# Low and high parts of the probabilities ahead of normalise and exponentials, W 64 bytes further on, norms and residuals elsewhere in the order

## The chip, the cores and the metric

The kernel runs on one core of a Trainium2 chip. The metric is the time of one execution on the device in microseconds. Each engine (TensorE, called PE in the profile; VectorE, DVE; ScalarE, ACT; GpSimd, POOL; SyncE, SP, which only issues DMAs) runs its own list of instructions in order, and the lists meet at semaphores: an instruction adds to one, another waits until it has a value.

## The reference

The input x is 4 batches of 512 tokens by 512 values. A first block adds to x a layer norm of x plus a vector for each batch. The second is a transformer block whose shift, scale and gate come from a condition vector:

```
ada = cond @ ada_w + ada_b                     # shift1, scale1, gate1, shift2, scale2, gate2
x1  = ln(x) * (1 + scale1) + shift1
q, k, v = split(x1 @ qkv_w + qkv_b)            # 16 heads of 128
p   = softmax(q @ k.T * 128**-0.5)             # 512 x 512 for each batch and head
x   = x + gate1 * ((p @ v) @ out_w + out_b)
x2  = ln(x) * (1 + scale2) + shift2
x   = x + gate2 * (gelu(x2 @ ffn_w1 + ffn_b1) @ ffn_w2 + ffn_b2)    # 512 -> 2048 -> 512
```

## The kernel before

Each matrix product is made of three on float32r operands: every operand is kept as a high part and a low part (the rest), and high x high, high x low and low x high are summed in PSUM. One matmul has a stationary operand of 128 x 128 and a moving one of 128 x 512. So a product over 512 is 12 matmuls, and each tile that feeds a product needs two instructions beside it, one that makes the high part and one that subtracts it.

**Tiling.** Attention is 64 heads in a row, n = 0 to 63: four groups g of four heads, in each group the four batches b, in each batch the group's four heads. `pe_order` (line 54) writes TensorE's order out by hand, in tiles:

- X: transposes of the normalised x into xT, 16 for a batch (stage 0 ahead of attention, stage 1 ahead of the MLP)
- K, Q: one head's keys and queries; W is stationary, xT moving (12 matmuls each)
- S: scores, four tiles of 3 matmuls, both operands from QK
- D: probabilities times V, four quarters of 3 matmuls, which together are the tile O; V is stationary, probT moving
- V, Y: values of a batch's four heads (xT stationary, W moving), and attention's output product (O stationary, W moving), four tiles of 12 each; they stand behind every fourth head, V of the batch at hand and Y of the batch before
- H, Z: the MLP in 16 units u (four batches in each of four column groups): H has W stationary and xT moving, Z has the hidden tile stationary and W moving. The hidden tile of unit 0 lies in W, those of the others in probT or V.

A head n is worked as K(n), Q(n), D(n-4), S(n): LAG = 4, so D comes four heads behind its scores. Between them lies the way of the probabilities, in quarters t or j:

- VectorE takes the max of each S tile, ScalarE the exponential with the row sum (line 847), VectorE the reciprocal ("inv"), GpSimd multiplies ("normalise", line 705), VectorE transposes blocks of 32 in place ("turn", line 1057).
- SP stores the head to p_mid (`send_out`, line 427) when all four turns are done, and loads it turned as rawT (`bring_back`, line 434), a quarter as soon as that quarter's low part of the head before is done. In its loop for head n SP issues send_out(n-1), then what `others(n)` has for that head, then bring_back(n-2).
- ScalarE casts rawT to the high part ("cut", line 854), GpSimd subtracts it ("low_part", line 710), and D takes both.

**The order of the others.** ScalarE and VectorE run along the list of tiles as TensorE ends them, and after a tile the extras that `ACT_EXTRA` and `DVE_EXTRA` (lines 129 to 167) hang on it. These are cuts for ScalarE; inv, turn and the norm steps for VectorE: stage 0's "sum" (x plus the batch's vector, with its moments), "aff" and "mom" (first layer norm and the moments for the second), "hat0" (the normalised x that X transposes), and at the end "res" (attention's residual, with moments) and "hat1". GpSimd's order is its loop over the heads (lines 716 to 769): in head n it runs, for each quarter, a low part of head n-3 and a normalise of head n; around that it splits weights into high and low parts in W (`split_pieces`, two or three instructions each for four pieces), takes inverse standard deviations, adds beta to acc (`add_beta`) and adds x to the residual (`add_xx`):

```
for t in range(TT):
    if n >= LAG:
        low_part(n - LAG + 1, t)
    ...
    normalise(n, t)
```

PSUM has four banks for S and H (ps_s) and four that all other tiles take in turn (ps_m); a tile waits until the fourth tile before it has been read (`NEED`, line 122).

**Memory.** Tensors in SBUF are allocated in the order of lines 189 to 239, one behind the other, each from a multiple of 32 bytes. By that list acc begins at byte 640 of a partition, W at 33408 (261 x 128), xT at 131008 (1023 x 128 + 64), and V, probT, O and QK a multiple of 8192 behind xT. acc holds x, then attention's sum, then the output; raw takes weights as loaded, and also the normalised x of batches 1 to 3 and x brought back; rawT takes the turned probabilities, and x of batch 3.

Of the kernel before, what the change touches and what calls it, by code (L numbers as in the profile page):

```python
# [11 lines left out]
P = 128  # L12
B = 4
S = 512
# [110 lines left out]
def put(extra, tile, *items):  # L125
    extra.setdefault(tile, []).extend(items)
# [3 lines left out]
for _n in range(NH):  # L130
    _d = ("O", _n - 1)
    if _n == 0:
        put(ACT_EXTRA, ("S", LAG - 1, 3), *[("cut", 0, j) for j in range(TT)])
    elif _n + LAG - 1 < NH:
        put(ACT_EXTRA, _d, ("cut", _n, 0), ("cut", _n, 1))
        put(ACT_EXTRA, ("S", _n + LAG - 1, 0), ("cut", _n, 2))
        put(ACT_EXTRA, ("S", _n + LAG - 1, 1), ("cut", _n, 3))
    else:
        put(ACT_EXTRA, _d, *[("cut", _n, j) for j in range(TT)])
    _next = clump_tiles(_n)[1][:2] if clump(_n) else (("K", _n + 1), ("Q", _n + 1))  # L140
    put(DVE_EXTRA, ("S", _n, 2), ("inv", _n, 0))
    put(DVE_EXTRA, ("S", _n, 3), ("inv", _n, 1), ("turn", _n, 0), ("inv", _n, 2))
    put(DVE_EXTRA, _next[0], ("inv", _n, 3), ("turn", _n, 1), ("turn", _n, 2))
    put(DVE_EXTRA, _next[1], ("turn", _n, 3))
# [10 lines left out]
for _b in (2, 3):  # L155
    _n = HG * _b
    _y, _v = clump_tiles(_n - 1)
    put_stage0(_b, [("O", _n - 8)] * 2 + [("O", _n - 7)] * 2, [("O", _n - 6), ("O", _n - 5), _v[0], _v[1]],
               [_v[2], _v[2], _v[3], _v[3]])
RES_AT = [clump_tiles(NH - 9)[0], clump_tiles(NH - 5)[0], [("O", NH - 4), ("H", 0, 1), ("O", NH - 3), ("H", 0, 3)],  # L160
          [("Y", G - 1, B - 1, i) for i in range(TT)]]
HAT1_AT = [[("O", NH - 10)] * 2 + [("O", NH - 9)] * 2, [("V", G - 1, B - 1, i) for i in range(TT)],
           [("Z", 0, 2)] * 2 + [("Z", 0, 3)] * 2, [("H", 2, i) for i in range(TT)]]
# [6 lines left out]
def build(nc, x, cond, rms_w, Wk, Wo, gamma, beta, ada_w, ada_b, qkv_w, qkv_b, out_w, out_b,  # L170
          ffn_w1, ffn_b1, ffn_w2, ffn_b2, out):
    ctx = ExitStack()
    with ctx:
# [15 lines left out]
        acc = sb("acc", [P, B * TT, D])  # L189
        W = sb("W", [P, 4, 2, 4, 512], F32R)  # L190
# [7 lines left out]
        neg_max = sb("neg_max", [P, TT])  # L198
        row_sum = sb("row_sum", [P, TT])
# [410 lines left out]
        def _(pool):  # L610
# [87 lines left out]
            for i in range(TT):  # L698
                nc.gpsimd.tensor_tensor(raw[:, i, :], acc[:, TT + i, :], proj[:, :], ALU.add).then_inc(pool_sum, 1)
            split_pieces(MO, MO, 3, src=raw2)  # L700
# [15 lines left out]
            for n in range(NH):  # L716
                g, b, h = head(n)
                m = n % SLOTS
                if n == 0:
                    inverse_std(2)  # L720
                    add_beta(1)
# [4 lines left out]
                if n in (7, 11):  # L726
                    add_beta(b + 1, range(3, 4))
                if n == NH - 1:
                    used("Q", n)
                    split_pieces(MQ, FFN_AT[0][0], R_MLP)  # L730
                for t in range(TT):
                    if n >= LAG:
                        low_part(n - LAG + 1, t)
                    if m == 15 and g < G - 1 and t < 2:
                        used("K", n - 1 + t)
                        split_pieces(MK, MK, 4 * g + 4, range(2 + t, 3 + t))
                    normalise(n, t)
# [14 lines left out]
                if n == LAG - 1:  # L752
                    for j in range(TT):
                        low_part(0, j)
                if n in (5, 9):
                    inverse_std(2 * (b + 1))
                    add_beta(b + 1, range(1))
                if n in (6, 10):
                    add_beta(b + 1, range(1, 3))
# [7 lines left out]
                if n == NH - 1:  # L767
                    used("V", G - 1, B - 1, TT - 1)
                    split_pieces(MO, FFN_AT[0][1], R_MLP + 1)
# [536 lines left out]
```

## Time and profile before

Three runs: 1602.43, 1602.66 (median) and 1602.71 us. The profiled execution took 1602.59 us, of which the span from the first to the last instruction is 1600.8 us; TensorE's granted clock was 0.978 of full speed on the mean.

| | busy, us | share | instructions |
|---|---|---|---|
| PE, matmuls | 1511.1 | 94% | 6414 |
| PE, weight loads (beside them) | 1195.4 | 75% | 6414 |
| DVE | 905.5 | 57% | 1581 |
| POOL | 762.8 | 48% | 795 |
| ACT | 566.2 | 35% | 1166 |

By stretches of the span TensorE's busy share and granted clock are: to 140 us (first block, weights, first heads) 74% and 0.91; 140 to 320 us (heads 4 to 11) 86% and 0.93; 320 to 1080 us 100% and 1.00; 1080 to 1226 us (last heads, start of the MLP) 88% and 0.94; from there on 98% and 0.99. How to read it: matmuls overlap, so a row of several has a length that holds the last one's tail, and the distance from one row's start to the next is the better measure. In brackets behind a row stands the engine's idle time ahead of it and what ended it. Idle time of an engine costs only where TensorE waits for it in the end.

### The profile page before, as it was taken

The page shows a single profiled execution, that of the slowest core. Times are in us where ns is not written, and L with a number is a line of the kernel's source. Part 1 is how long each engine was busy: PE and PEld are TensorE (multiplying, and loading weights), DVE is VectorE, ACT ScalarE, POOL GpSimd, SP SyncE. Part 2 cuts the span into 40 slices and gives each one's busy share as a digit, 9 for nine tenths or more (in the row PEclk, how much of TensorE's full clock was granted, in tenths as well). Part 3 has the DMA queues.
Part 4 walks back from the last instruction along what each step waited for, and adds up shares of the span by engine and source line. Part 5 has one row for each costly group of instructions (what it writes and reads, how often), then busy time and mean ns, then how long its engine had stood idle before and what let it go on. Part 6 is the DMA issues. An engine that isn't in the chain of part 4 may idle for free.

```text
span 1600.8 us, 17872 instructions
## 1 busy us (share of the span) xinstructions
PE 1511.1 (94%) x6414; PEld 1195.4 (75%) x6414; DVE 905.5 (57%) x1581; ACT 566.2 (35%) x1166; POOL 762.8 (48%) x795
## 2 busy tenths in 40 slices
PE   4797888899999999999999999999987999999998
PEld 2276676788888888878888888887865778888886
DVE  5667767764645646546465464677735644333355
ACT  1034434353533635436354362543732221111110
POOL 2833635476744638647354783753764204222000
PEclk9899999999999999999999999999998999999999
DMA  8435755585846648566384774857566376223233
GB/s 322 150 106 163 210 174 132 153 256 166 234 129 172 171 138 242 152 192 176 108 236 135 214 197 132 228 138 206 165 200 207 110 227 242 97 92 128 106 125 99
DMA packets 218378, 273.32 MB, mean 171 GB/s; under 512 B 12705, under 2 KB 143841, under 8 KB 215209
## 3 DMA queue, kind: packets, MB, share of 16 engines
q1 hardware_dynamic: 218288, 272.17, 57.3%
q8 instruction: 51, 0.84, 0.2%
q14 instruction: 39, 0.31, 0.1%
HBM read 175.60 MB, written 96.53 MB: 170 GB/s over the span
## 4 chain that ended last, share of the span: by engine, by line
PE 74%; DVE 11%; POOL 7%; DMA 3%; ACT 2%; SPq 2%; issue 2%; DVEq 0%; POOLq 0%
PE ps_m L1168 55%; PE ps_s L1168 18%; POOL probT L710 3%; POOL prob L705 2%; DVE neg_max L1047 1%; DVE stats L935 1%; DVE acc L969 1%; DVE raw L883 1%; POOL W L648 1%; DMA raw<-x_mid 1%; DVE raw L966 1%; SPq L409 1%; PE ps_m L1176 1%; DMA rawT<-p_mid 1%; DMA raw<-in_L_cond_ffn_w 1%
## 5 line engine op out<-in xcount | busy, mean ns | idle before, releaser
L710 POOL TENSOR_TENSOR probT<-rawT,probT 128x512 fp32r<-128x512 f32 x256 | 333.8, 1306 | 351.1 <-ACT probT L854 349.9
L1168 PE MATMUL ps_m<-xT,W 128*128 128x512 f32 x1536 | 364.5, 393 | 0.3 <-DVE xT L1004 0.3
L1168 PEld LDWEIGHTS ps_m<-xT,W 128*128 128x128 f32 x1536 | 289.3, 189 | 65.1 <-DVE xT L1004 1.3
L705 POOL TENSOR_SCALAR prob<-prob,row_inv 128x512 f32<-128x512 f32 x256 | 178.5, 698 | 89.9 <-DVE row_inv L1052 89.2
L1057 DVE STREAM_TRANSPOSE prob<-prob 128x512 f32<-128x512 f32 x256 | 179.4, 702 | 71.3 <-POOL prob L705 68.8
L1168 PE MATMUL ps_m<-probT,V 128*128 128x512 f32 x768 | 196.9, 402 | 22.7 <-POOL probT L710 21.8
L847 ACT ACTIVATE prob<-ps_s,neg_max 128x512 f32<-128x512 f32 x256 | 175.1, 690 | 77.6 <-DVE neg_max L1047 77.6
L1168 PE MATMUL ps_s<-QK 128*128 128x512 f32 x768 | 190.5, 398 | 3.2 <-DVE QK L1006 3.2
L1168 PEld LDWEIGHTS ps_m<-probT,V 128*128 128x128 f32 x768 | 145.3, 193 | 63.4 <-POOL probT L710 24.4
L1168 PE MATMUL ps_m<-W,O 128*128 128x512 f32 x768 | 187.1, 401 | 5.4 <-DVE V L1004 5.4
L1168 PE MATMUL ps_m<-W,xT 128*128 128x512 f32 x768 | 182.3, 395 | 1.2 <-POOL W L648 1.2
L806 ACT ACTIVATE QK<-ps_m,cols 128x512 fp32r<-128x512 f32 x128 | 87.4, 693 | 265.5 <-PE ps_m L1168 265.5
L1168 PE MATMUL ps_s<-xT,W 128*128 128x512 f32 x768 | 179.8, 394 | 0.0
L1168 PEld LDWEIGHTS ps_m<-W,O 128*128 128x128 f32 x768 | 146.4, 191 | 42.1 <-DVE V L1004 6.5
L1168 PEld LDWEIGHTS ps_s<-QK 128*128 128x128 f32 x768 | 147.5, 193 | 35.9 <-DVE QK L1006 4.5
L1168 PEld LDWEIGHTS ps_m<-W,xT 128*128 128x128 f32 x768 | 143.6, 187 | 37.3 <-issue 2.4
L1168 PEld LDWEIGHTS ps_s<-xT,W 128*128 128x128 f32 x768 | 144.5, 188 | 32.7
L1006 DVE SCALAR_TENSOR_TENSOR QK<-ps_m,cols,QK 128x512 fp32r<-128x512 f32 x128 | 95.5, 746 | 119.9 <-ACT QK L806 119.9
L1047 DVE TENSOR_REDUCE neg_max<-ps_s 128x1 f32<-128x512 f32 x256 | 162.2, 678 | 0.2
L854 ACT CAST probT<-rawT 128x512 fp32r<-128x512 f32 x256 | 150.8, 614 | 18.5 <-DMA rawT<-p_mid 18.1
L646 POOL TENSOR_SCALAR W<-raw 128x512 fp32r<-128x512 f32 x96 | 62.5, 651 | 169.7 <-DMA raw<-in_L_cond_ffn_w 147.2
L863 ACT ACTIVATE prob<-ps_s,cols 128x512 f32<-128x512 f32 x64 | 43.9, 688 | 269.2 <-PE ps_s L1168 269.2
(136 smaller groups left out, 1325.3 us busy)
## 6 DMA issues: line engine op xcount, KB each, us to landing
p_mid<-prob SPq DMA_DIRECT2D x256, 256.0 KB, 4.3
rawT<-p_mid SPq DMA_DIRECT2D x256, 256.0 KB, 3.9
xT<-xT_mid SPq DMA_DIRECT2D x96, 512.0 KB, 6.0
xT_mid<-xT SPq DMA_DIRECT2D x8, 2048.0 KB, 7.4
raw<-in_L_cond_qkv_w SPq DMA_DIRECT2D x12, 1024.0 KB, 5.8
raw<-in_L_cond_ffn_w SPq DMA_DIRECT2D x8, 1024.0 KB, 8.5
acc<-in_x SPq DMA_DIRECT2D x4, 1024.0 KB, 8.5
ada_raw<-in_L_cond_ada_w SPq DMA_DIRECT2D x4, 1024.0 KB, 10.9
```

The lines of the kernel that those rows point to most:

```text
L409: sp.dma_start(acc[:, TT * b + i, :], bcast(row, P)).then_inc(acc_init[b], 16)
L646: nc.gpsimd.tensor_scalar(hi, src, 1.0, 1.0, ALU.mult, ALU.mult).then_inc(w_hi, 1)
L705: nc.gpsimd.tensor_scalar(prob_tile(n, t), prob_tile(n, t), row_inv[:, t:t + 1], 1.0, ALU.mult, ALU.mult).then_inc(norm_done, 1)
L710: nc.gpsimd.tensor_tensor(probT[:, LO, j, :], rawT[:, j, :], f(probT[:, HI, j, :]), ALU.subtract).then_inc(c_lo, 1)
L806: nc.scalar.activation(dst, bank, ACT.Identity, bias=bias).then_inc(hi_done, 1)
L847: nc.scalar.activation(prob_tile(n, t), by_block(ps_s[:, t, :]), ACT.Exp, bias=neg_max[:, t:t + 1], accum_out=row_sum[:, t:t + 1]).then_in ...
L854: nc.scalar.copy(probT[:, HI, j, :], rawT[:, j, :]).then_inc(c_hi, 1)
L863: nc.scalar.activation(x4[:, j, :], four[j], ACT.Gelu, bias=cols[:, 3 * H + 4 * (n // B) + j:3 * H + 4 * (n // B) + j + 1]) \
L1006: v.scalar_tensor_tensor(out=dst, in0=bank, scalar=bias, in1=f(hi_part), op0=ALU.add, op1=ALU.subtract).then_inc(m_free, 1)
L1047: v.tensor_reduce(neg_max[:, t:t + 1], ps_s[:, t, :], axis=AX_X, op=ALU.max, negate=True).then_inc(max_done, 1)
L1057: v.transpose(prob_tile(n, t), prob_tile(n, t)).then_inc(turned, 1)
L1168: last = mm(out_ap, stationary(a, k), moving(c, k), start=(k == 0 and n == 0), stop=(k == last_k - 1 and n == len(PAIRS) - 1))
```

## The change

- ScalarE: all four cuts of head n stand behind O of head n-1 (those of head 0 behind Q of head 3), ahead of the next S tiles' exponentials. Before, two of them stood behind the exponentials of the first two S tiles, and those of head 0 behind the last S tile of head 3.
- GpSimd: in each head the four low parts first, then the four normalises. Those of head 0 come in head 3, ahead of its normalises; before, behind them. The splits of the MLP's first weights in head 63 stand behind its normalises. beta of batch 1 is added ahead of the split of MO's first weights, not at head 0; beta of batches 2 and 3 in two steps of two tiles, behind heads 5 and 6 (9 and 10).
- VectorE: the turns stand one place later: the first behind K of the next head (or the first V tile), the other three behind Q (or the second V tile). aff, mom and hat0 of batches 2 and 3 come up to one tile earlier. The residuals of batch 2 stand behind O of heads 62 and 63 and two Z tiles (before: O of heads 60 and 61 and two H tiles), those of batch 3 behind X of batch 2 (before: in the Y tiles), hat1 of batch 2 behind the last H tile of unit 1 and the first Y tile.
- Memory: neg_max and row_sum (16 bytes a partition each, 32 in the list) are allocated ahead of W. W, raw, prob, wide, proj, ident, cols and ada_cols so begin 64 bytes further on (W at 33472); acc, row_inv and all behind it stay.

```diff
--- before.py
+++ after.py
@@ -128,20 +128,12 @@
 
 ACT_EXTRA, DVE_EXTRA = {}, {}
 for _n in range(NH):
-    _d = ("O", _n - 1)
-    if _n == 0:
-        put(ACT_EXTRA, ("S", LAG - 1, 3), *[("cut", 0, j) for j in range(TT)])
-    elif _n + LAG - 1 < NH:
-        put(ACT_EXTRA, _d, ("cut", _n, 0), ("cut", _n, 1))
-        put(ACT_EXTRA, ("S", _n + LAG - 1, 0), ("cut", _n, 2))
-        put(ACT_EXTRA, ("S", _n + LAG - 1, 1), ("cut", _n, 3))
-    else:
-        put(ACT_EXTRA, _d, *[("cut", _n, j) for j in range(TT)])
+    put(ACT_EXTRA, ("Q", LAG - 1) if _n == 0 else ("O", _n - 1), *[("cut", _n, j) for j in range(TT)])
     _next = clump_tiles(_n)[1][:2] if clump(_n) else (("K", _n + 1), ("Q", _n + 1))
     put(DVE_EXTRA, ("S", _n, 2), ("inv", _n, 0))
-    put(DVE_EXTRA, ("S", _n, 3), ("inv", _n, 1), ("turn", _n, 0), ("inv", _n, 2))
-    put(DVE_EXTRA, _next[0], ("inv", _n, 3), ("turn", _n, 1), ("turn", _n, 2))
-    put(DVE_EXTRA, _next[1], ("turn", _n, 3))
+    put(DVE_EXTRA, ("S", _n, 3), ("inv", _n, 1), ("inv", _n, 2))
+    put(DVE_EXTRA, _next[0], ("inv", _n, 3), ("turn", _n, 0))
+    put(DVE_EXTRA, _next[1], ("turn", _n, 1), ("turn", _n, 2), ("turn", _n, 3))
 
 
 def put_stage0(b, sums, affs, hats):
@@ -155,12 +147,12 @@
 for _b in (2, 3):
     _n = HG * _b
     _y, _v = clump_tiles(_n - 1)
-    put_stage0(_b, [("O", _n - 8)] * 2 + [("O", _n - 7)] * 2, [("O", _n - 6), ("O", _n - 5), _v[0], _v[1]],
-               [_v[2], _v[2], _v[3], _v[3]])
-RES_AT = [clump_tiles(NH - 9)[0], clump_tiles(NH - 5)[0], [("O", NH - 4), ("H", 0, 1), ("O", NH - 3), ("H", 0, 3)],
-          [("Y", G - 1, B - 1, i) for i in range(TT)]]
+    put_stage0(_b, [("O", _n - 8)] * 2 + [("O", _n - 7)] * 2, [("O", _n - 6)] * 2 + [("O", _n - 5), _v[0]],
+               [_v[1], _v[1], _v[2], _v[2]])
+RES_AT = [clump_tiles(NH - 9)[0], clump_tiles(NH - 5)[0], [("O", NH - 2), ("Z", 0, 1), ("O", NH - 1), ("Z", 0, 3)],
+          [("X", 1, 2, KT - 1)] * TT]
 HAT1_AT = [[("O", NH - 10)] * 2 + [("O", NH - 9)] * 2, [("V", G - 1, B - 1, i) for i in range(TT)],
-           [("Z", 0, 2)] * 2 + [("Z", 0, 3)] * 2, [("H", 2, i) for i in range(TT)]]
+           [("H", 1, 3)] * 2 + [("Y", G - 1, B - 1, 0)] * 2, [("H", 2, i) for i in range(TT)]]
 for _b in range(B):
     for _i in range(TT):
         put(DVE_EXTRA, RES_AT[_b][_i], ("res", _b, _i))
@@ -187,6 +179,8 @@
 
 
         acc = sb("acc", [P, B * TT, D])
+        neg_max = sb("neg_max", [P, TT])
+        row_sum = sb("row_sum", [P, TT])
         W = sb("W", [P, 4, 2, 4, 512], F32R)
         raw = sb("raw", [P, 4, 512])
         prob = sb("prob", [P, 2, TT * S])
@@ -195,8 +189,6 @@
         ident = sb("ident", [P, P])
         cols = sb("cols", [P, 64])
         ada_cols = sb("ada_cols", [P, 4, KT, B])
-        neg_max = sb("neg_max", [P, TT])
-        row_sum = sb("row_sum", [P, TT])
         row_inv = sb("row_inv", [P, TT])
         stats = sb("stats", [P, TT, 6])
         mean_var = sb("mean_var", [P, TT, 2])
@@ -697,6 +689,7 @@
             pool.wait_ge(proj_loaded, 16)
             for i in range(TT):
                 nc.gpsimd.tensor_tensor(raw[:, i, :], acc[:, TT + i, :], proj[:, :], ALU.add).then_inc(pool_sum, 1)
+            add_beta(1)
             split_pieces(MO, MO, 3, src=raw2)
 
             def normalise(n, t):
@@ -718,19 +711,14 @@
                 m = n % SLOTS
                 if n == 0:
                     inverse_std(2)
-                    add_beta(1)
                 if m == 3 and g:
                     split_pieces(MV, MV, 4 * g + 2, range(3, 4))
                 if m == 7 and g:
                     split_pieces(MO, MO, 4 * g + 3, range(3, 4))
-                if n in (7, 11):
-                    add_beta(b + 1, range(3, 4))
-                if n == NH - 1:
-                    used("Q", n)
-                    split_pieces(MQ, FFN_AT[0][0], R_MLP)
                 for t in range(TT):
-                    if n >= LAG:
+                    if n >= LAG - 1:
                         low_part(n - LAG + 1, t)
+                for t in range(TT):
                     if m == 15 and g < G - 1 and t < 2:
                         used("K", n - 1 + t)
                         split_pieces(MK, MK, 4 * g + 4, range(2 + t, 3 + t))
@@ -749,14 +737,11 @@
                     split_pieces(MO, MO, 4 * g + 3, range(m - 4, m - 3))
                 if n == 1:
                     inverse_std(3)
-                if n == LAG - 1:
-                    for j in range(TT):
-                        low_part(0, j)
                 if n in (5, 9):
                     inverse_std(2 * (b + 1))
-                    add_beta(b + 1, range(1))
+                    add_beta(b + 1, range(2))
                 if n in (6, 10):
-                    add_beta(b + 1, range(1, 3))
+                    add_beta(b + 1, range(2, 4))
                 if n in (7, 11):
                     inverse_std(2 * (b + 1) + 1)
                 if n in (NH - 8, NH - 4):
@@ -765,6 +750,8 @@
                 if n in (NH - 7, NH - 3):
                     add_xx((n - NH + 7) // 4, range(2, 4))
                 if n == NH - 1:
+                    used("Q", n)
+                    split_pieces(MQ, FFN_AT[0][0], R_MLP)
                     used("V", G - 1, B - 1, TT - 1)
                     split_pieces(MO, FFN_AT[0][1], R_MLP + 1)
             for n in range(NH - LAG + 1, NH):
```

## Rows read from the trace of the kernel before

**Rows 1.** Page, part 4: the last chain, shares of the span by engine.
```profile
PE 74%; DVE 11%; POOL 7%; DMA 3%; ACT 2%; SPq 2%; issue 2%; DVEq 0%; POOLq 0%
```

**Rows 2.** Waits from 140 to 320 us: engine, line, what ended them; us, times, longest.
```profile
PE ps_m L1168 <- POOL probT L710: 16.8, 15, 4.5
PE ps_m L1176 <- DVE raw L988: 8.1, 2, 4.0
ACT probT L854 <- DMA rawT<-p_mid: 5.4, 2, 4.6
```

**Rows 3.** Timeline, passage to MLP: start, length, instruction, count, idle before and its releaser.
```profile
1177.47 13.42 PE L1168 MATMUL ps_m<-W,O 128*128 128x512 f32 x48 [5.36 <-DVE V L1004]
...
1211.19 0.69 DVE L979 TENSOR_TENSOR acc<-acc,wide 128x512 f32<-128x512 f32 x1 [13.13 <-DMA raw<-x_mid]
...
1226.49 7.20 PE L1168 MATMUL ps_m<-W 128*128 128x512 f32 x24 [6.76 <-issue]
...
1268.90 5.86 PE L1168 MATMUL ps_m<-W,V 128*128 128x512 f32 x24 [2.31 <-DVE xT L1004]
```

**Rows 4.** Timeline of PE, two heads and Y in the dense stretch.
```profile
504.40 11.36 PE L1168 MATMUL ps_m<-W,O 128*128 128x512 f32 x48
515.60 5.76 PE L1168 MATMUL ps_m<-xT,W 128*128 128x512 f32 x24
521.20 2.90 PE L1168 MATMUL ps_m<-probT,V 128*128 128x512 f32 x12
523.94 2.88 PE L1168 MATMUL ps_s<-QK 128*128 128x512 f32 x12
526.66 5.66 PE L1168 MATMUL ps_m<-xT,W 128*128 128x512 f32 x24
```

**Rows 5.** Timeline of PE in the MLP, Z and H.
```profile
1236.29 5.62 PE L1168 MATMUL ps_m<-W 128*128 128x512 f32 x24
1241.74 11.17 PE L1168 MATMUL ps_s<-xT,W 128*128 128x512 f32 x48
...
1338.48 11.36 PE L1168 MATMUL ps_s<-xT,W 128*128 128x512 f32 x48
1349.68 11.36 PE L1168 MATMUL ps_m<-W,probT 128*128 128x512 f32 x48
```

**Rows 6.** PE groups, 320 to 1080 us: count, busy us, mean ns, idle before.
```profile
L1168 PE MATMUL ps_m<-xT,W 128*128 128x512 f32 x1116 | 264.1, 392 | 0.0
...
L1168 PE MATMUL ps_m<-W,xT 128*128 128x512 f32 x528 | 125.2, 395 | 1.2 <-POOL W L648 1.2
```

**Rows 7.** Timeline of POOL, the start of attention.
```profile
99.05 0.19 POOL L665 TENSOR_SCALAR rstd<-mean_var 128x4 f32<-128x4 f32 x1 [14.22 <-DVE mean_var L936]
...
100.32 5.04 POOL L675 TENSOR_TENSOR acc<-acc,wide 128x512 f32<-128x512 f32 x4
```

**Rows 8.** Timeline of PE, K and Q of heads 8, 9 and 10.
```profile
231.83 5.67 PE L1168 MATMUL ps_m<-xT,W 128*128 128x512 f32 x24
...
242.78 5.66 PE L1168 MATMUL ps_m<-xT,W 128*128 128x512 f32 x24
...
257.42 5.66 PE L1168 MATMUL ps_m<-xT,W 128*128 128x512 f32 x24
```

**Rows 9.** Page, part 5: the low parts on POOL.
```profile
L710 POOL TENSOR_TENSOR probT<-rawT,probT 128x512 fp32r<-128x512 f32 x256 | 333.8, 1306 | 351.1 <-ACT probT L854 349.9
```

**Rows 10.** Windows, 320 to 1080 us: busy us of PE, PEld, DVE, ACT, POOL; clock, DMA.
```profile
320.00:1080.00 760.00, 758.82 (x3300) 618.48 (x3299) 427.94 (x798) 341.92 (x739) 462.99 (x483) 1.00 0.64 180
```

**Rows 11.** Chain of waits in head 9: start, length, piece.
```profile
241.65 1.73 DVE raw L959
...
244.36 0.70 DVE raw L959
```

**Rows 12.** Timeline of SP and ACT in the dense stretch.
```profile
539.24 5.44 SPq L440 DMA_DIRECT2D rawT<-p_mid  x4
...
549.97 0.61 ACT L854 CAST probT<-rawT 128x512 fp32r<-128x512 f32 x1
```

## Prediction

> **What bounds the kernel now.** I read the chain of waits first. It runs 74% of the span on TensorE and 7% on GpSimd [rows 1], so I ask where TensorE waits and where it works slowly. Next come the waits by stretch and TensorE's timeline. Before 320 us TensorE waits for GpSimd's low parts, 16.8 us in 15 waits, and twice for the normalised x, 8.1 us [rows 2]. From 320 to 1160 us it all but follows itself: K and Q, D, S of head after head, no gap between the rows. From 1160 to 1270 us the passage from attention to MLP holds it up, for V, for the hidden tiles, for xT [rows 3]. After that it is dense again.
>
> In the dense stretches one thing is odd: products of one shape don't take one time. A row's length holds some 0.16 us of tail, so start to start is better. S takes 523.94 to 526.66, 2.72 us for 12, which is 226.7 ns each; D 2.74 us for 12; Y 504.40 to 515.60, 11.20 us for 48, which is 233.3 ns; K and Q (the row less its tail) 5.60 and 5.50 us for 24 [rows 4]. In the MLP, less the tail, Z takes 11.20 us for 48, but Z of unit 0, whose hidden tile lies in W, 5.46 us for 24, 227.5 ns; H takes 11.01 or 11.20 us for 48 [rows 5]. By the allocation list W starts on a multiple of 128 bytes; xT, V, probT, O and QK start 64 bytes off one. The quick products (S, D, Z of unit 0) have both operands on the same side, the slow ones (V, Y, other Z, K, Q, H) mix. Shape, type and width of the moving operand are the same in all.
>
> **The change part by part.**
>
> *W moved by 64 bytes.* It puts W where the others are, 64 bytes off a multiple of 128. If the side is what counts, all products come to 226.7 ns. From 320 to 1080 us V and Y are 2 x 528 [rows 6], at 6.6 ns less: 7.0 us. K and Q are 1116; with one head of a batch's four at 5.60 us and three at 5.50 [rows 4], they take 230 ns on the mean, 3.3 ns too many: 3.7 us. In the MLP Z of units 1 to 15 are 720, at 6.6 ns 4.8 us; the 768 of H lose between 2.7 and 6.6 ns [rows 5], nearer the lower, which more of its units have: at 4 ns 3 us. From 1080 to 1270 us I count 0.5 us, since waits decide there, and before 320 us nothing. Sum 19 us. Bounds: nothing (rival A), and 23 us, with all of H at 6.6 ns and the first stretch too. TensorE is the bound in both dense stretches, so the sum comes off the end.
>
> The Trainium skill says in "SBUF — State Buffer", section "Who interferes with whom", that TensorE has two read ports and never waits on another engine. By that rule the place of an operand would not matter and this term would be 0 us. The trace disagrees as far as it goes, with 233.3 against 226.7 ns for one shape [rows 4]; no row here shows W at its new place.
>
> *beta of batch 1 added earlier.* Its four adds, 5.04 us, stand straight ahead of the first normalise, and GpSimd had been idle 14.22 us before [rows 7]. Now they stand ahead of the split of MO, and both fit into that idle time with 9 us to spare. The first normalise comes 5 us earlier. VectorE is late next: batch 1's norm steps now follow its turns without a gap, and I let 1.5 us reach K of head 4. Low part 0 moves from behind normalise 3 to ahead of it, so it lies under K and Q of head 4, and the longest wait for low parts, 4.5 us [rows 2], goes. Together 6 us; bounds 2 (VectorE takes the first back and half of the second stays) and 9 (all 5 and 4.5 come).
>
> *Low parts and their casts first, turns later, norms earlier.* In the first stretch a step with norm work takes 14.64 us (242.78 to 257.42), the one before it, without waits at D, 10.95 [rows 8]. There each low part stands behind a normalise, and that behind the reciprocal, the max and VectorE's norm steps. With the low parts first D needs behind O only four casts, 2.4 us at 0.61 [rows 12], and four low parts, 5.2 us at 1.31 [rows 9]; S, K and Q, 8.2 us [rows 4], cover that. VectorE is late next. It is busy 428 us in the dense stretch [rows 10] of 46.5 heads, 9.2 us a head, of which V's and Y's 88 tiles at about 0.7 us are 1.3. To the other 7.9 us come two sums with moments: one takes 2.71 us, of which 1.03 us is a sum slowed from 0.70 to 1.73 beside a low part [rows 11], so 1.7 us alone. That makes 11.3 us of work. It will not run without idle time (K's high part comes behind the exponentials, and both sums now stand beside low parts), so I take 12.9, midway to 14.64. Some 1.7 of 3.7 us a step then comes. Heads 5 and 6 gain less, since rawT of head 2 is late in any case, behind the 2 MB store of xT and four loads into acc on the DMA queues (ScalarE's 5.4 us [rows 2]); all four casts now hold the exponentials until it lands. The norms of batches 2 and 3 come one V tile earlier, and nothing of GpSimd's holds their turns there, so the hats are done before the transposes are due and most of the 8.1 us [rows 2] goes. Of 12.3 (16.8 less 4.5) and 8.1, 20.4 us, I take 14. Bounds 0 (rival B) and 22.
>
> In the dense stretch this costs nothing as long as rawT is there in time: GpSimd's eight instructions of a head end when they did, the last turn stands behind two more turns and so about 1 us later, and the store of prob and the loads of rawT in SP's queue behind it; but these loads waited for the low parts, which no longer have normalises between them.
>
> *End of attention.* GpSimd splits the MLP's first weights ahead of head 63's low and normalise; VectorE's turns wait for that, V's low part stands behind them, Y waits 5.36 us and then runs 13.42 instead of 11.36 us [rows 3, 4]. With the split behind the normalises, 7.4 us go. Late next is the chain that the split frees: raw, the next weights, x brought back, rawT of heads 62 and 63. The split ends some 3 us later, but the weight load behind it waited in SP's queue for low parts that now come some 10 us earlier, so I take this chain to move with TensorE. Batch 2's residuals no longer hold VectorE for 13.13 us, which is what kept the hidden tiles and Z of unit 0 back (6.76 us idle) [rows 3]; as D of head 63 waits for its rawT right behind, I count none of that: bounds -4 and +6. Batch 3's residuals behind X's low parts take away 2.31 us before Z of unit 1 [rows 3]. Sum 10 us; bounds 5 and 16.
>
> Together 19 + 6 + 14 + 10 = 49 us. The profiled execution took 1602.59 us, the median of the runs is 1602.66: **1554 us**.
>
> **The rivals.**
>
> *A: the place does nothing.* TensorE's two reads don't meet, and the 233.3 ns has another cause that goes with W. For it: H has two lengths with its operands on the same sides [rows 5], so the side is not all. Against: Z of unit 0, slow in all other units, is quick where both operands lie in W. 30 us are left: 1573 us. This is what the skill's rule above would give.
>
> *B: the first stretch stays bound.* VectorE beside the low parts, and the late rawT ahead of the exponentials, take what the low parts give; the 14 us fall away: 1568 us. For it: 1.73 against 0.70 us [rows 11]. Against: VectorE's work adds up to less than the step.
>
> *C: slower.* With four casts ahead of the exponentials ScalarE needs all of rawT right behind O. In the dense stretch SP issues the four loads from 539.24 us on for 5.44 us, and the fourth cast ran at 549.97 [rows 12]; it now stands two exponentials earlier, near 548.3. If the fourth quarter lands later than that, the exponentials, the high parts of K and Q behind them and the next S wait, in each of the 52 heads of the dense part. It decides once it lands so late that Q's high part comes behind D. Against: the fourth cast's row has no wait in it, and the loads' own wait shrinks. At 1.5 us a head less the 49: 1632 us.
>
> **How the numbers follow.** The forecast has 0.55, its own range is 1542 to 1566; A 0.22, B 0.15, C 0.05, and 0.03 for more than the forecast's bounds. A and B together would be 1587. For 8 in 10 I take 1534 to 1584. About 0.2%, 3 us, is what a measurement of this kernel tells from no change. All but C are faster: 0.93; slower 0.05; the same 0.02.
>
> **What would show it.** Y and Z at 10.88 us for 48, K with Q at 5.44: the first term holds; at 11.20, A. In the first stretch D without waits for GpSimd and norm steps near 12.9 us: the new order holds; VectorE's work or ScalarE's wait for rawT in their place, B. No wait ahead of the last V's Y, and Z of unit 1 right behind X. Casts that wait for rawT between 320 and 1080 us would be C. Above 1584 us the prediction is wrong, and also if the gain comes while these rows stay as they are.

## The result, and the profile after

The changed kernel takes 1557.35 us (median of four runs, 1556.20 to 1559.24); the kernel before, run beside it, 1602.68. The ratio is 0.9713, 95% interval 0.9695 to 0.9731. The forecast was 1554 us, between 1534 and 1584. In the profiled executions the span went from 1600.8 to 1556.2 us. TensorE's tiles have the same order in both, so 44.6 us can be shared out by where each tile starts:

| from the start of | to the start of | before, us | after, us | difference | forecast |
|---|---|---|---|---|---|
| the span | K(0) | 80.62 | 80.38 | -0.2 | 0 |
| K(0) | K(13) | 246.75 | 226.22 | -20.5 | -20 |
| K(13) | K(56) | 719.34 | 707.20 | -12.1 | -10.7 |
| K(56) | H of unit 4 | 269.57 | 264.59 | -5.0 | -10.5 |
| H of unit 4 | Z of unit 15 | 267.58 | 261.12 | -6.5 | -7.8 |
| Z of unit 15 | the end | 16.92 | 16.70 | -0.2 | 0 |

The last row of the page's part 4 first (compare [rows 1]): TensorE's share of the chain rose from 74 to 80%, GpSimd's fell from 7 to 2%.

```profile
PE 80%; DVE 9%; DMA 3%; ACT 3%; POOL 2%; SPq 2%; issue 1%; DVEq 0%; POOLq 0%
```

TensorE's timeline in a dense stretch, Y, K with Q, D and S (start, length, instruction, count). Start to start Y takes 10.88 us for 48 and K with Q 5.44 for 24; 11.20 and 5.50 to 5.60 it was in [rows 4]. All four kinds now run at 226.7 ns.

```profile
480.68 11.04 PE L1155 MATMUL ps_m<-W,O 128*128 128x512 f32 x48
491.56 5.60 PE L1155 MATMUL ps_m<-xT,W 128*128 128x512 f32 x24
497.00 2.88 PE L1155 MATMUL ps_m<-probT,V 128*128 128x512 f32 x12
499.72 2.88 PE L1155 MATMUL ps_s<-QK 128*128 128x512 f32 x12
```

The groups of TensorE from 320 to 1080 us (count, busy us, mean ns, idle before): K, Q and V have a mean of 389 ns, where [rows 6] had 392 and 395. These ns hold some overlap, so only their difference is to be read.

```profile
L1155 PE MATMUL ps_m<-xT,W 128*128 128x512 f32 x1099 | 256.7, 389 | 0.0
...
L1155 PE MATMUL ps_m<-W,xT 128*128 128x512 f32 x576 | 132.5, 389 | 0.0
```

The window of that stretch and ScalarE's waits in it (waits: us, times, longest). TensorE is busy for all of its 760 us; ScalarE's cuts wait for rawT six times, and TensorE does not wait behind them.

```profile
320.00:1080.00 760.00, 760.00 (x3355) 629.30 (x3354) 435.49 (x824) 348.29 (x744) 465.87 (x488) 1.00 0.68 184
...
ACT probT L841 <- DMA rawT<-p_mid: 6.7, 6, 2.9
```

The waits from 140 to 320 us: TensorE's for low parts went from 16.8 us in 15 [rows 2] to 6.0 in 4, the wait at the normalised x is gone, and a wait for Q's low part, which VectorE makes, came in its place. ScalarE's wait for rawT grew from 5.4 to 11.5 us.

```profile
ACT probT L841 <- DMA rawT<-p_mid: 11.5, 3, 10.4
...
PE ps_s L1155 <- DVE QK L993: 8.0, 5, 3.7
...
PE ps_m L1155 <- POOL probT L703: 6.0, 4, 5.1
```

TensorE there: D of head 2 holds 5.07 of those 6.0 us, behind its late rawT. K(9) to K(10), a step with norm work, takes 11.93 us, 14.64 before [rows 8], and what is left in it is VectorE.

```profile
169.68 5.46 PE L1155 MATMUL ps_m<-probT,V 128*128 128x512 f32 x12 [5.07 <-POOL probT L703]
...
230.53 5.60 PE L1155 MATMUL ps_m<-xT,W 128*128 128x512 f32 x24
235.97 2.88 PE L1155 MATMUL ps_m<-probT,V 128*128 128x512 f32 x12
238.75 0.73 PE L1155 MATMUL ps_s<-QK 128*128 128x512 f32 x2
240.06 2.57 PE L1155 MATMUL ps_s<-QK 128*128 128x512 f32 x10 [0.58 <-DVE QK L993]
242.46 5.60 PE L1155 MATMUL ps_m<-xT,W 128*128 128x512 f32 x24
```

The passage to the MLP: Y of batch 2 follows the last V without a wait (5.36 us before), Z of unit 0 waits 0.69 us (6.76), Z of unit 1 0.88 (2.31) [rows 3]. Against that D of heads 62 and 63 wait 6.03 and 3.66 us for their low parts (3.63 and nothing before), and the transposes of batch 3 wait 6.86 us for the norm, a row that before does not have.

```profile
1135.30 11.05 PE L1155 MATMUL ps_m<-W,O 128*128 128x512 f32 x48
...
1172.81 4.76 PE L1155 MATMUL ps_m<-probT,V 128*128 128x512 f32 x12 [6.03 <-POOL probT L703]
1178.26 5.70 PE L1155 MATMUL ps_m<-W 128*128 128x512 f32 x24 [0.69 <-issue]
1187.29 1.62 PE L1155 MATMUL ps_m<-probT,V 128*128 128x512 f32 x3 [3.32 <-POOL probT L703]
1189.25 4.03 PE L1155 MATMUL ps_m<-probT,V 128*128 128x512 f32 x9 [0.34 <-POOL probT L703]
...
1223.13 5.74 PE L1155 MATMUL ps_m<-W,V 128*128 128x512 f32 x24 [0.88 <-DVE xT L991]
...
1252.05 3.65 PE L1163 MATMUL ps_m<-ident,acc 128*128 128x128 f32 x16 [6.86 <-DVE acc L975]
```

A wait costs more than its length here. When the kernel before began Y after 5.36 us of idle time, the granted clock was 0.50, the lower of its two levels (1.2 GHz); the first matmuls of that row stand 427 ns apart, and the clock is back at 1.00 from 1181.80 us on. Of the 2 us by which Y ran longer [rows 3] 1.7 are that. In the changed kernel the clock is 0.50 behind the wait of 6.86 us as well: the 16 transposes take 3.65 us, where batch 2's take 1.91. The windows on the start of both rows, before and after (the clock is the third number from the end):

```profile
1177.47:1180.00 2.53, 2.53 (x6) 2.04 (x7) 0.84 (x3) 0.00 (x0) 2.53 (x4) 0.50 0.40 113
```
```profile
1252.05:1254.00 1.95, 1.95 (x10) 1.95 (x11) 1.04 (x2) 0.79 (x2) 0.98 (x1) 0.50 0.81 330
```

### The profile page after: what moved, and what is told of

It is laid out like the page before. It is cut to its first block, busy times and chain, and to the rows that moved or that the text cites. A ratio compares the mean times of both kernels' runs of the same rounds, so it can differ in the third digit from the quotient of the medians.

```text
span 1556.2 us, 17869 instructions
## 1 busy us (share of the span) xinstructions
PE 1481.0 (95%) x6414; PEld 1192.5 (77%) x6414; DVE 906.1 (58%) x1581; ACT 572.1 (37%) x1166; POOL 769.7 (49%) x795
## 4 chain that ended last, share of the span: by engine, by line
PE 80%; DVE 9%; DMA 3%; ACT 3%; POOL 2%; SPq 2%; issue 1%; DVEq 0%; POOLq 0%
PE ps_m L1155 59%; PE ps_s L1155 19%; DMA rawT<-p_mid 3%; ACT prob L834 1%; DVE stats L922 1%; DVE prob L1044 1%; DVE raw L870 1%; PE ps_m L1163 1%; DVE acc L956 1%; DVE QK L993 1%; POOL W L640 1%; POOL probT L703 1%; DVE raw L953 0%; SPq L423 0%; PE ps_m L1118 0%
## 5 line engine op out<-in xcount | busy, mean ns | idle before, releaser
L1155 PE MATMUL ps_m<-xT,W 128*128 128x512 f32 x1536 | 359.5, 389 | 0.9 <-DVE xT L991 0.9
L1155 PE MATMUL ps_m<-probT,V 128*128 128x512 f32 x768 | 193.3, 401 | 17.4 <-POOL probT L703 16.5
L698 POOL TENSOR_SCALAR prob<-prob,row_inv 128x512 f32<-128x512 f32 x256 | 174.7, 705 | 31.4 <-DVE row_inv L1039 30.7
L1155 PEld LDWEIGHTS ps_s<-QK 128*128 128x128 f32 x768 | 146.5, 192 | 44.6 <-DVE QK L993 14.3
L1155 PE MATMUL ps_m<-W,O 128*128 128x512 f32 x768 | 177.8, 390 | 0.0
L1155 PE MATMUL ps_m<-W,xT 128*128 128x512 f32 x768 | 177.2, 389 | 0.0
L1044 DVE STREAM_TRANSPOSE prob<-prob 128x512 f32<-128x512 f32 x256 | 166.3, 687 | 17.6 <-POOL prob L698 16.4
L841 ACT CAST probT<-rawT 128x512 fp32r<-128x512 f32 x256 | 147.2, 621 | 38.7 <-DMA rawT<-p_mid 35.9
```

The source lines that it names most:

```text
L698: nc.gpsimd.tensor_scalar(prob_tile(n, t), prob_tile(n, t), row_inv[:, t:t + 1], 1.0, ALU.mult, ALU.mult).then_inc(norm_done, 1)
L841: nc.scalar.copy(probT[:, HI, j, :], rawT[:, j, :]).then_inc(c_hi, 1)
L1044: v.transpose(prob_tile(n, t), prob_tile(n, t)).then_inc(turned, 1)
L1155: last = mm(out_ap, stationary(a, k), moving(c, k), start=(k == 0 and n == 0), stop=(k == last_k - 1 and n == len(PAIRS) - 1))
```

## The experiments

Two questions: is it the place of W, and what about the place; and what does each move of the order give. In the first group ns are means from one matmul's start to the next within a tile (distances over 300 ns left out), worked out from all matmuls of the trace; counting them across tiles too moves a mean by up to 0.2 ns. "Distance" is xT's first byte less W's, by the allocation list; V, probT, O and QK lie a multiple of 8192 behind xT.

| kernel | W at | xT at | distance modulo 256 | V, Y, Z (units 1 to 15), ns | K, Q, ns | median, us | ratio to before (95%) |
|---|---|---|---|---|---|---|---|
| before | 33408 | 131008 | 64 | 233.3 | 229.7 | 1602.68 | |
| changed | 33472 | 131008 | 0 | 226.7 | 226.7 | 1557.35 | 0.9713 (0.9695 to 0.9731) |
| w_only | 33472 | 131008 | 0 | 226.8 | 226.8 | 1588.01 | 0.9892 (0.9868 to 0.9915) |
| others_to_w | 33408 | 130944 | 0 | 226.8 | 226.8 | 1586.48 | 0.9884 (0.9861 to 0.9906) |
| order_only | 33408 | 131008 | 64 | 233.3 | 229.9 | 1577.07 | 0.9825 (0.9800 to 0.9850) |
| w_by_32 | 33440 | 131008 | 32 | 233.4 | 233.1 | 1613.09 | 1.0054 (1.0036 to 1.0072) |
| w_by_192 | 33600 | 131008 | 128 | 233.1 | 232.9 | 1584.68 | 0.9871 (0.9856 to 0.9886) |
| w_by_320 | 33728 | 131008 | 0 | 226.7 | 226.7 | 1556.98 | 0.9703 (0.9687 to 0.9719) |

**w_only: the place of W alone.**

```diff
         acc = sb("acc", [P, B * TT, D])
+        neg_max = sb("neg_max", [P, TT])
+        row_sum = sb("row_sum", [P, TT])
         W = sb("W", [P, 4, 2, 4, 512], F32R)
...
-        neg_max = sb("neg_max", [P, TT])
-        row_sum = sb("row_sum", [P, TT])
```

> The kernel before with one edit of the change: neg_max and row_sum are allocated ahead of W, so W, raw, prob, wide, proj, ident, cols and ada_cols lie 64 bytes further on; every order is that of before. Theory (the two operands of a matmul on the same side of a multiple of 128 bytes run at 226.7 ns, on different sides slower): V, Y and Z of 12 come to 226.7 ns start to start, K, Q and H too, 12.4 us less from 320 to 1080 us and 6.5 to 8 after 1226, so 1581 to 1586 us. Rival (the place does nothing and the quicker rows of the changed kernel come from its order of the engines): V and Y stay at 233.3 ns and the time at 1602 us.

Its ratio to the kernel before is 17 us of 1602.7 (14 to 21); the median is 2 us above what was expected, in a group whose runs of the kernel before had a median of 1605.17. From TensorE's timeline Y takes 10.88 us start to start with nothing else of the change in place:

```profile
634.43 11.04 PE L1168 MATMUL ps_m<-W,O 128*128 128x512 f32 x48
645.31 5.60 PE L1168 MATMUL ps_m<-xT,W 128*128 128x512 f32 x24
```

K(13) to K(56) takes 709.36 us, 10.0 less than before, and H of unit 4 to Z of unit 15 261.12, the changed kernel's time. K(0) to K(13) takes 249.22, not less than before: there waits decide, as forecast.

**others_to_w: the other operands moved to W's side.**

```diff
-        neg_max = sb("neg_max", [P, TT])
-        row_sum = sb("row_sum", [P, TT])
         row_inv = sb("row_inv", [P, TT])
...
         rawT = sb("rawT", [P, TT, S])
+        neg_max = sb("neg_max", [P, TT])
+        row_sum = sb("row_sum", [P, TT])
```

> The kernel before with W, raw and prob left where they are, and neg_max and row_sum allocated last, behind rawT, so that xT, V, probT, O, QK and rawT (and row_inv, stats and the small ones ahead of xT) lie 64 bytes lower: W and the others are all on a multiple of 128 bytes. Theory of sides: all products at 226.7 ns as with W moved, 1581 to 1586 us. Rival (it is W's own place that counts, 64 bytes off being better): S and D stay quick or get slower, V, Y and Z stay at 233.3 ns, 1602 us or more. Rival (it is raw's or prob's place): 1602 us.

W, raw and prob stand where they were, and the gain is the same as with W moved. So it is neither W's own place nor raw's or prob's, but where the two operands of a matmul lie to one another.

**order_only: the change without the place.**

```diff
-        neg_max = sb("neg_max", [P, TT])
-        row_sum = sb("row_sum", [P, TT])
         W = sb("W", [P, 4, 2, 4, 512], F32R)
...
+        neg_max = sb("neg_max", [P, TT])
+        row_sum = sb("row_sum", [P, TT])
         row_inv = sb("row_inv", [P, TT])
```

> The changed kernel with neg_max and row_sum allocated where they were, behind ada_cols, so W is back on a multiple of 128 bytes; all its orders stay. Theory (place and order are separate gains that add up): V, Y and Z back at 233.3 ns, 1557.4 plus 19 to 20 us, so 1575 to 1579 us, and K of head 13 still some 20 us earlier than before. Rival (the place makes the order work, or the other way round): K of head 13 falls back by over 5 us, or the time stays under 1570 us.

28 us of the gain are the order's (ratio 0.9825), 17 the place's (0.9892); together 45, as measured: the two add up. K(13) starts at 307.19 us, 327.38 before.

**w_by_32 and w_by_192: how near is near enough.** In the first row_sum alone goes ahead of W of the kernel before; in the second the changed kernel gets 128 bytes more:

```diff
+        row_sum = sb("row_sum", [P, TT])
         W = sb("W", [P, 4, 2, 4, 512], F32R)
...
-        row_sum = sb("row_sum", [P, TT])
```
```diff
+        stats = sb("stats", [P, TT, 6])
+        mean_var = sb("mean_var", [P, TT, 2])
         W = sb("W", [P, 4, 2, 4, 512], F32R)
...
-        stats = sb("stats", [P, TT, 6])
-        mean_var = sb("mean_var", [P, TT, 2])
```

> The kernel before with row_sum alone allocated ahead of W: W, raw, prob and what lies between them and ada_cols move by 32 bytes, so W is 32 bytes behind a multiple of 128 and xT, V, probT, O and QK 64 behind. If the side is counted in whole 64 bytes, W stays on its side and the rows stay at 233.3 ns, 1602 us. If any difference of the two places modulo 128 costs, the same; if it costs by its size, some 230 ns, 1592 us; if 32 bytes cross a line of their own, rows above 233.3 ns and over 1605 us. I take 1602 us.

> The changed kernel with stats and mean_var (128 bytes in the list) allocated ahead of W as well: W at byte 33600, 128 bytes further than in the changed kernel, so it and xT have the same remainder modulo 128 and not the same modulo 256; all orders are the changed kernel's. Theory (the remainder modulo 128 counts): all products stay at 226.7 ns, 1556 to 1559 us. Rival (modulo 256, or the like): V, Y and Z above 230 ns, 1567 us or more.

Both went against what I took. With 32 bytes V, Y and Z stay slow and K and Q get slower too, 5.60 us for 24 in every head, so the kernel is slower than before. Timeline of w_by_32, Y and K with Q:

```profile
640.07 11.36 PE L1168 MATMUL ps_m<-W,O 128*128 128x512 f32 x48
651.27 5.76 PE L1168 MATMUL ps_m<-xT,W 128*128 128x512 f32 x24
```

And 128 bytes are not a whole turn: in w_by_192 W and xT have the same remainder modulo 128, and 25 to 27 us of the change's 45 are gone (by ratio and by medians). K with Q, then D, which has no W in it and stays quick but for a little:

```profile
631.34 5.76 PE L1155 MATMUL ps_m<-xT,W 128*128 128x512 f32 x24
636.94 2.92 PE L1155 MATMUL ps_m<-probT,V 128*128 128x512 f32 x12
```

**w_by_320: 256 bytes further.** row_inv, stats, mean_var, rstd, minus_half and the gap go ahead of W of the changed kernel:

```diff
+        row_inv = sb("row_inv", [P, TT])
...
+        sb("gap_before_x", [P, 4])
         W = sb("W", [P, 4, 2, 4, 512], F32R)
```

> The changed kernel with row_inv, stats, mean_var, rstd, minus_half and the gap (256 bytes in the list) allocated ahead of W as well: W at byte 33728, 256 bytes further than in the changed kernel; xT and the rest stay. W's distance to xT is then again a multiple of 256, as in the changed kernel, but an even one. Theory (the remainder modulo 256 counts): all products at 226.7 ns, 1556 to 1559 us. Rival (modulo 512 or 1024, or the one distance of the changed kernel): V, Y and Z at 233 ns, 1575 us or more.

Quick again, at a distance 256 bytes shorter than the changed kernel's, 380 x 256 bytes in place of 381 x 256:

```profile
633.86 5.60 PE L1155 MATMUL ps_m<-xT,W 128*128 128x512 f32 x24
639.30 2.88 PE L1155 MATMUL ps_m<-probT,V 128*128 128x512 f32 x12
```

So of the distances tried, the two that are multiples of 256 bytes (one of them at two places) are quick, and those with 32, 64 and 128 over are slow. Others were not tried.

**low_back: the order of the low parts undone.** Cuts, GpSimd's loop and the turns as before, the rest as changed:

```diff
-                for t in range(TT):
-                    if n >= LAG - 1:
-                        low_part(n - LAG + 1, t)
                 for t in range(TT):
+                    if n >= LAG:
+                        low_part(n - LAG + 1, t)
```

> The changed kernel with ScalarE's cuts, GpSimd's loop (low part and normalise in turns, low parts of head 0 behind head 3's normalises) and VectorE's turns as before; place of W, beta, norms, residuals and the split of MQ as changed. Theory (the low parts ahead of the normalises are what takes TensorE's waits at D away): some 4.5 us for head 0's and 8 for the others come back ahead of head 13, 1568 to 1572 us, with waits of TensorE for low parts near 15 us from 140 to 320 us. Rival (the norms' places did it, the order is hidden): under 1562 us.

1572.60 us (ratio 0.9797, 0.9782 to 0.9811), 0.6 above the expected bound. K(0) to K(13) takes 239.51 us, 13.3 more than in the changed kernel. Five kernels here have the changed order in this stretch and W at a quick distance (changed, w_by_320, mq_back, res3_back, both_ends), and they take from 226.22 to 228.09 us, so a difference under 2 us can't be told from none. Cuts, loop and turns were undone together; what each of them gives is not shown. TensorE's waits for low parts are back, 4.48 us ahead of D of head 0 and then one of about 0.95 ahead of each quarter. The waits line is of 140 to 320 us, the rows are of the timeline:

```profile
PE ps_m L1165 <- POOL probT L711: 19.8, 18, 4.5
```
```profile
144.73 4.83 PE L1165 MATMUL ps_m<-probT,V 128*128 128x512 f32 x12 [4.48 <-POOL probT L711]
...
161.31 0.97 PE L1165 MATMUL ps_m<-probT,V 128*128 128x512 f32 x3 [0.94 <-POOL probT L711]
163.22 0.96 PE L1165 MATMUL ps_m<-probT,V 128*128 128x512 f32 x3 [0.94 <-POOL probT L711]
```

**norms_back: aff, mom, hat0 and beta of batches 2 and 3 on the tiles of before.**

```diff
-    put_stage0(_b, [("O", _n - 8)] * 2 + [("O", _n - 7)] * 2, [("O", _n - 6)] * 2 + [("O", _n - 5), _v[0]],
-               [_v[1], _v[1], _v[2], _v[2]])
+    put_stage0(_b, [("O", _n - 8)] * 2 + [("O", _n - 7)] * 2, [("O", _n - 6), ("O", _n - 5), _v[0], _v[1]],
+               [_v[2], _v[2], _v[3], _v[3]])
```

> The changed kernel with aff, mom and hat0 of batches 2 and 3 on the tiles of before, and beta of batches 2 and 3 in the steps of before. Theory: the transposes X of batches 2 and 3 wait for the hats again, 5 to 8 us, 1562 to 1565 us, and D's waits stay away. Rival (VectorE's work sets the pace wherever it stands, or the low order alone let the hats be in time): 1556 to 1559 us, no wait at the transposes.

1561.44 us (0.9728, 0.9713 to 0.9742), 0.6 below the expected range; by the interval alone it can't be told from the changed kernel. The wait at the transposes is back, 9.1 us in two; K(0) to K(13) takes 230.13 us, 3.9 more than in the changed kernel. Nearly all of the other 5 us are made up by TensorE's waits for VectorE at S, 3.7 in place of 8.0 us: with the norms earlier VectorE is the late one there.

```profile
PE ps_m L1165 <- DVE raw L977: 9.1, 2, 4.5
PE ps_m L1157 <- POOL probT L703: 5.3, 1, 5.3
PE ps_s L1157 <- DVE QK L995: 3.7, 6, 0.9
```

**beta_back: beta of batch 1 at head 0.**

```diff
-            add_beta(1)
             split_pieces(MO, MO, 3, src=raw2)
...
                 if n == 0:
                     inverse_std(2)
+                    add_beta(1)
```

> The changed kernel with beta of batch 1 added at head 0, ahead of the first normalise, as before. The prediction's share of this move was 1.5 us, that of low part 0 4.5: theory, K of head 4 starts 1.5 to 4 us later than in the changed kernel, and what reaches the end is 0 to 3 us, 1557 to 1561 us. Rival (all 5 us of the four adds reach the end): 1562 us.

1559.55 us (0.9719, 0.9702 to 0.9735), which by itself can't be told from the changed kernel. In the trace K of head 4 starts 59.13 us after K of head 0, 2.3 us later than in the changed kernel (56.82), as expected. At K(13) it is 1.8 us (228.03), no more than kernels of one order differ by, so nothing is shown to reach the end.

**mq_back: the split of the MLP's first weights ahead of head 63's low parts and normalises.**

```diff
+                if n == NH - 1:
+                    used("Q", n)
+                    split_pieces(MQ, FFN_AT[0][0], R_MLP)
                 for t in range(TT):
                     if n >= LAG - 1:
...
-                    used("Q", n)
-                    split_pieces(MQ, FFN_AT[0][0], R_MLP)
                     used("V", G - 1, B - 1, TT - 1)
```

> The changed kernel with the split of the MLP's first weights again ahead of head 63's low parts and normalises. Theory: Y of batch 2 waits for the last V's low part again, 5 us, and runs some 2 us longer; behind it part is given back, since D of heads 62 and 63 waits for rawT there anyway (6.0 and 3.3 us in the changed kernel): 1561 to 1565 us. Rival (all of it is given back at D of heads 62 and 63): 1556 to 1559 us, H of unit 1 starting near 1198.6 us as in the changed kernel. Rival (worse, the normalises of head 63 late move the last rawT too): over 1567 us.

1564.10 us (0.9746, 0.9728 to 0.9764). Y waits 8.34 us for V, and D of head 62 2.33 in place of 6.03: of 8.3 us 5.7 reach H of unit 1 (190.48 us from K(56), 184.79 in the changed kernel) and 4.5 H of unit 4 (269.11 and 264.59). What is given back by H of unit 1 is mostly what head 62 would have waited for its rawT in any case; behind that, the transposes of batch 3 and Z of unit 2 after them take 14.3 us in place of 15.5, from the first's start to the start of the row behind them, though the wait ahead is the same 6.86 us.

```profile
1147.60 10.65 PE L1156 MATMUL ps_m<-W,O 128*128 128x512 f32 x36 [8.34 <-DVE V L992]
...
1179.82 4.77 PE L1156 MATMUL ps_m<-probT,V 128*128 128x512 f32 x12 [2.33 <-POOL probT L703]
```

**res3_back: batch 3's residuals in the Y tiles again.**

```diff
-          [("X", 1, 2, KT - 1)] * TT]
+          [("Y", G - 1, B - 1, i) for i in range(TT)]]
```

> The changed kernel with the residuals of batch 3 in the last four Y tiles, as before, and all else as changed. Theory (this part of the change moved a wait and made it longer: 2.3 us ahead of Z of unit 1 before, 6.9 us ahead of X of batch 3 after): Z of unit 1 starts about 2.5 us later than in the changed kernel, the wait at X of batch 3 goes, 1552 to 1555 us. Rival (the prediction's step, which had the move save 2.3 us): 1559 to 1560 us.

1552.94 us (0.9683, 0.9668 to 0.9697), the lowest time here; in the profiled executions the span is 1550.5 us, 5.7 less than the changed kernel's. Z of unit 1 waits 2.31 us as before, and the transposes of batch 3 don't wait. From K(56) to H of unit 4 it takes 258.38 us, 6.2 less than the changed kernel and 11.2 less than before: this part of the change is a loss.

```profile
1224.84 7.09 PE L1155 MATMUL ps_m<-W,V 128*128 128x512 f32 x24 [2.31 <-DVE xT L991]
...
1248.09 1.91 PE L1163 MATMUL ps_m<-ident,acc 128*128 128x128 f32 x16
```

In the changed kernel the residuals run only once X's low parts are done, so GpSimd's inverse standard deviation comes late, and hat1 and the transposes behind it. GpSimd's row there:

```profile
1236.45 0.19 POOL L657 TENSOR_SCALAR rstd<-mean_var 128x4 f32<-128x4 f32 x1 [27.55 <-DVE mean_var L923]
```

**both_ends: the residuals half and half, and head 62's rawT sooner.**

```diff
-          [("X", 1, 2, KT - 1)] * TT]
+          [("Y", G - 1, B - 1, 1), ("Y", G - 1, B - 1, 2)] + [("X", 1, 2, KT - 1)] * 2]
...
+            bring_back(NH - 2)
             sp.wait_ge(raw_free, R_MLP + 2)
             load_x_back(2)
-            bring_back(NH - 2)
...
                     split_pieces(MQ, FFN_AT[0][0], R_MLP)
+                    for j in range(TT):
+                        low_part(NH - LAG + 1, j)
                     used("V", G - 1, B - 1, TT - 1)
...
-            for n in range(NH - LAG + 1, NH):
+            for n in range(NH - LAG + 2, NH):
```

> The changed kernel with three moves that its trace points to: the residuals of batch 3 two behind Y tiles 1 and 2 and two behind X of batch 2; the low parts of head 61 ahead of the split of the MLP's second weights on GpSimd; the load of head 62's rawT ahead of that of batch 2's x in SP's queue. Theory: two residuals fewer ahead of the norm take 4.8 of the 6.9 us ahead of X of batch 3, and rawT of head 62, issued some 4 us earlier and without x's loads beside it, takes 3 to 4 of the 6.0 us ahead of D of head 62: 1547 to 1551 us. Rival (rawT's way is bound by the transfer and D of head 63 gives it back): 1552 to 1554 us. Rival (the split of W, now later, holds Z of unit 0): 1557 us or more.

1554.08 us (0.9687, 0.9673 to 0.9702): the gain at D of head 62 was given back at D of head 63. Its timeline on TensorE, then SP's:

```profile
1168.69 3.97 PE L1157 MATMUL ps_m<-probT,V 128*128 128x512 f32 x9 [3.27 <-POOL probT L703]
...
1189.69 5.46 PE L1157 MATMUL ps_m<-probT,V 128*128 128x512 f32 x12 [10.15 <-POOL probT L703]
...
1249.45 2.97 PE L1165 MATMUL ps_m<-ident,acc 128*128 128x128 f32 x16 [2.12 <-DVE acc L977]
```
```profile
1155.31 5.46 SPq L432 DMA_DIRECT2D rawT<-p_mid  x4
1167.18 1.91 SPq L408 DMA_DIRECT2D raw<-x_mid  x4
...
1173.52 2.37 SPq L432 DMA_DIRECT2D rawT<-p_mid  x4
```

x brought back waits for the split of W, which now runs later, and head 63's rawT is issued behind it. In the chain of waits (start, length, piece) that load is the longest piece between 1150 and 1260 us:

```profile
1173.52 14.05 DMA rawT<-p_mid
```

Up to Z of unit 0 the kernel is 4.4 us ahead of the changed one, at H of unit 1 2.1 behind. The residuals' half did what it should: 2.12 us at batch 3's transposes in place of 6.86.

## Why the prediction was right, and where it was not

**W moved: 19 us, measured 16.5 to 18.6.** The two dense stretches lost 12.1 and 6.5 us; some 2 of the first are the order's (K(13) to K(56) is 709.36 us in w_only and 707.20 in the changed kernel). Rival A is out: no change of order is in w_only, and rows that the order leaves alone got quicker. What the step said of the cause was too wide: "a multiple of 128" is not the rule, by w_by_192. That the sum held was luck: 64 bytes happen to bring the distance to a multiple of 256, and 192 bytes, as good by the step's rule, would have made K and Q slower than before. That H had two lengths on the same sides [rows 5], which I held for rival A, was a sign that the side was not all. Why the distance counts, and why K and Q of the kernel before lose less than V and Y (3.0 against 6.6 ns) but nearly as much as they at 32 and 128, no run shows.

The Trainium skill says in "SBUF — State Buffer", section "Who interferes with whom", that "PE and ACT never wait on anyone". The prediction read this as a rule by which the place of TensorE's own operands is free. So read it does not agree with these runs, which show 233.3 against 226.7 ns by place alone, and the measurement decides.

**The first stretch: 6 and 14 us, measured 20.5.** Undone one at a time, the low order with head 0's low parts is worth 13.3 us and the norms 3.9, each to some 2 us; beta moved K of head 4 by 2.3 us, where the step had 1.5, and what of it reaches K(13) is not shown. VectorE is late next, as the step had it, and a step with norm work takes 11.93 us, nearer to the 11.3 of VectorE's bare work than to the 12.9 that I took. Rival B is out. The late rawT of head 2 is there as well, and larger: ScalarE waits 10.4 us for it and D of head 2 5.07. The sum has no term for the granted clock beyond Y's 2 us. By the distances between matmuls of more than 380 ns, where 230 is usual, the stretches at 0.50 cost the kernel before some 13 us and the changed one some 9 (an estimate), and 2 of the difference lie in this stretch.

**The end of attention: 10 us, measured 5.0.** This is the step that failed. Its split of the first weights was to give 7.4 us and gives 4.5 to 5.7, most of the rest being lost to rawT of head 62, which I took to move along with TensorE. "Batch 3's residuals behind X's low parts take away 2.31 us before Z of unit 1" is true of that row up to the 0.88 us that are left, but the step did not follow the residuals to the next that waits for them: the norm, hat1 and the transposes of batch 3, where 6.86 us come in. By res3_back the move costs 6.2 us; without it the stretch gains 11.2, near the forecast. The batch 2 residuals, which I counted at nothing, have 6.07 us less idle time ahead of Z of unit 0 beside them and 3.7 us more ahead of D of head 63; they were not undone alone, so their share stays open. What the split and batch 3's move leave of the 5.0 is 5.5 to 6.7 us (5.0 plus 6.2, less 5.7 or 4.5); it falls to batch 2's residuals, to hat1 and to W's place, and no run divides it.

**Rival C** came as a wait of ScalarE and cost nothing: the cuts wait 6.7 us in all for rawT between 320 and 1080 us and TensorE not at all.

## What to carry to other kernels

If products of one shape run at two rates, look at where their operands start: here the two operands of a matmul were quick only a multiple of 256 bytes apart, of the distances tried, and two small tensors allocated elsewhere were worth 17 us. When work is moved behind a tile to take it out of one wait, follow its own results to the instruction that needs them next: here that is where it came late. A transfer made earlier is worth only what the next one in the same queue leaves of it: in both_ends that was nothing.

## What was not expected of the hardware

A float32r matmul of 128 x 512 on two SBUF operands took 226.7 ns start to start where they lay a multiple of 256 bytes apart (two distances tried) and up to 233.4 at 32, 64 and 128 bytes over, 3% more. The dependence is not on the size of the difference: 32 bytes cost K and Q more (233.1 ns) than 64 (229.7).
